# RWKV chunks on TensorE: two sequences to a product through zero-padded 64x64 left factors, the padding made by scaled ScalarE copies and GpSimd masks

## Chip, cores and metric

One Trainium2 chip, one of its cores. The metric is the time of one execution on the device in microseconds (us); the shown time of the kernel before is the median of three runs, 2763.22 us (2762.61 to 2764.52). Lower is better. All data is float32.

## What is computed

The program runs six layers over x of shape (64, 32, 256): cross attention, an RWKV-7 time mix, a routed feed-forward, linear attention, self attention, and a second routed feed-forward, with a layer norm before each. The change touches the time mix alone. Its heart, for 64 sequences of 32 tokens and 4 heads of N = 64 channels:

```python
def rwkv7_op(r, w, k, v, a, b):
    decay = jnp.exp(-jnp.exp(w))
    S0 = jnp.zeros((Bq, H, N, N), r.dtype)
    def step(S, inp):
        rt, wt, kt, vt, at, bt = inp
        sa = jnp.einsum('bhij,bhj->bhi', S, at)
        S = S * wt[:, :, None, :] + sa[:, :, :, None] * bt[:, :, None, :] + vt[:, :, :, None] * kt[:, :, None, :]
        yt = jnp.einsum('bhij,bhj->bhi', S, rt)
        return (S, yt)
    _, y = jax.lax.scan(step, S0, (rs, ws, ks, vs, as_, bs))
```

r, k, v, the decay w, a and the gate g are projections of the token-shifted input; `out = (y * gn_scale + gn_offset + bonus) * g @ W_o` is added to x.

## The kernel before

`rwkv` works in chunk form: the recurrence over the 32 tokens of one sequence becomes products of 32x32 matrices. A loop of 4 blocks (`Fori(0, NBLK)` on each engine) takes 512 tokens, that is 16 sequences, at a time; its instructions are one body that each engine runs four times. The order of the work is written out by hand, engine by engine, and tied by semaphores.

A block has two parts. In the projection part TensorE makes 19 products of 512 columns (`PROJ`, L1025) into a ring of 6 PSUM banks, and ScalarE copies each one out (L1152 to L1173); TensorE reuses a bank only when ScalarE has emptied it (`proj_out`), and the norms `ns0`, `ns1` also wait for ScalarE's squares of k. VectorE mixes, takes the reciprocal of the norms, scans the log decays and makes the factors B, K and AR.

The second part, the chain, works on two halves u = 0, 1 of 8 sequences each, in turn. An array tile `[P, 8, ...]` holds 8 (pair, head) entries a; its 128 partitions are 4 sequences (`SPG`) of 32 tokens, so `rows(s)` is one sequence's 32 partitions. In order on TensorE (`halves(stages)`, each stage for u = 0 then u = 1):

- `s_b`, `s_k` (L1041): factor products, masked by VectorE (L1275) into `mrb` and `akrk`; VectorE also starts the inverse `invT` (L1280, L1282) and its 32x32 transpose `inv` (L1284).
- `s_xv` (L1065): akrk times the tokens' v, copied by ScalarE to `xs` (L1183).
- four levels l of a blockwise triangular inverse: `s_w(l)` (L1081) multiplies `eT[u][l]`, the masked `mrb` that GpSimd makes at L972, with `inv`; ScalarE copies the result to `ew` (L1188); `s_t(l)` (L1095) multiplies `invT` and `ew`; VectorE adds it to `inv` (L1293) and transposes (L1295), or at the last level adds to `invT` (L1297).
- `s_u` (L1107): invT times xs, copied to `us` (L1193). `s_y` (L1119, L1124): the output y, taken out by VectorE (L1306).

Each of these products has a 32-row left factor and there are 64 per stage for the two halves together (128 in `s_y`). After `s_y` VectorE gates (L1312, L1313) and TensorE multiplies with `Wo` (L1141).

GpSimd builds all masks once, before its loop (L922 to L957), ending with `merge_c`, and then signals `masks_ready`, for which VectorE waits just ahead of the scan (L1233). A float32 product is two weight-load and matmul pairs in the trace.

## Time and profile before

| | us |
|---|---|
| median of 3 runs | 2763.22 |
| the profiled execution's own time | 2770.36 |
| its span in the trace | 2768.6 |
| PE busy, share of the span | 2218.8 (80%) |
| DVE busy | 1553.0 (56%) |
| ACT busy | 1053.9 (38%) |
| POOL busy | 731.3 (26%) |
| mean granted TensorE clock, share of full speed | 0.877 |

PE is TensorE, PEld its weight loads, DVE VectorE, ACT ScalarE, POOL GpSimd. The time mix lies between about 1073 and 1477 us of the span, in four blocks of some 99 us. How busy an engine is over the whole span says little of this stage; it is read from its own stretch. A granted clock of 1.00 is 2.4 GHz and 0.50 is 1.2 GHz.

### The profile page before, as it was taken

How to read it: one execution, taken by the hardware profiler on the slowest of the kernel's cores; microseconds unless marked ns; L12 is line 12 of the kernel's file. 1: busy time of each engine (PE TensorE's matmuls, PEld its weight loads, DVE VectorE, ACT ScalarE, POOL GpSimd, SP SyncE). 2: the span in 40 equal slices, each digit the busy share in tenths (PEclk: the TensorE clock that was granted, in tenths of full speed). 3: DMA queues.
4: the chain of work that ended last, by engine and by line, in shares of the span. 5: the costliest groups of instructions: out<-in, count | busy, mean ns of one | idle time of the engine just before them, and what ended most of it. 6: DMA issues, size and time to landing. Idle time of an engine off the chain costs nothing. (4 is left out here: it accounts for less than half of the span.)

```text
span 2768.6 us, 69948 instructions
## 1 busy us (share of the span) xinstructions
PE 2218.8 (80%) x27686; PEld 1811.3 (65%) x27686; DVE 1553.0 (56%) x3199; ACT 1053.9 (38%) x2328; POOL 731.3 (26%) x708
## 2 busy tenths in 40 slices
PE   3899999999999996677664659963999997854795
PEld 2788888888888873444542537743999996543573
DVE  4676776777676665465455623344556554446624
ACT  1565555666555563133031013321444443212032
POOL 1222222222222223110011553321333333211432
PEclk7999999999999998677576779986999998857897
DMA  4100000000000000000004623342222221005234
GB/s 143 32 16 16 21 20 16 20 20 16 16 21 20 16 9 23 4 2 2 4 3 174 184 89 100 105 136 80 66 68 65 64 64 38 2 4 179 80 104 139
DMA packets 100372, 150.87 MB, mean 54 GB/s; under 512 B 16186, under 2 KB 68328, under 8 KB 97770
## 3 DMA queue, kind: packets, MB, share of 16 engines
q1 hardware_dynamic: 88746, 122.09, 15.4%
q0 software_dynamic: 10752, 25.25, 2.5%
q8 instruction: 133, 2.18, 0.3%
q10 hardware_dynamic: 704, 1.05, 0.2%
q14 instruction: 37, 0.30, 0.0%
HBM read 103.01 MB, written 49.47 MB: 55 GB/s over the span
## 5 line engine op out<-in xcount | busy, mean ns | idle before, releaser
L395 POOL TENSOR_TENSOR xm_cxl<-xm_cx,xm_cxh 128x512 fp32r<-128x512 f32 x64 | 81.8, 1279 | 655.1 <-ACT xm_cxh L567 655.1
L429 PE MATMUL xm_KA<-xa_wkvh,xm_cxh 128*128 128x512 f32 x512 | 212.1, 414 | 17.4 <-POOL xm_cxl L395 16.3
L628 ACT ACTIVATE xm_pr<-xm_sm,xm_neg 128x257 f32<-128x257 f32 x256 | 128.9, 505 | 216.6 <-DVE xm_neg L725 216.6
L429 PE MATMUL xm_KA<-xa_wkvh,xm_cxl 128*128 128x512 f32 x512 | 203.0, 397 | 0.0
L429 PE MATMUL xm_KA<-xa_wkvl,xm_cxh 128*128 128x512 f32 x512 | 202.9, 396 | 0.0
L2585 POOL TENSOR_TENSOR lm_cxl<-lm_cx,lm_cxh 128x512 fp32r<-128x512 f32 x64 | 82.6, 1291 | 255.3 <-DVE lm_cxh L2803 255.3
L764 DVE TENSOR_TENSOR xm_oT<-xm_S,xa_bv 128x512 f32<-128x512 f32 x64 | 44.3, 692 | 152.7 <-PE xm_S L539 152.7
L539 PE MATMUL xm_S<-xm_pT,xm_V 128*128 128x128 f32 x1024 | 128.2, 279 | 0.0
L390 POOL TENSOR_TENSOR xm_krs<-xm_kss,main_neg_half 128x8 f32<-128x8 f32 x64 | 104.8, 1638 | 80.6 <-DVE xm_kss L669 80.6
L539 PEld LDWEIGHTS xm_S<-xm_pT,xm_V 128*128 128x128 f32 x1024 | 120.4, 193 | 5.2 <-issue 5.2
L429 PEld LDWEIGHTS xm_KA<-xa_wkvh,xm_cxh 128*128 128x128 f32 x512 | 97.0, 189 | 40.5 <-POOL xm_cxl L395 16.5
L551 PE MATMUL xm_KA<-xa_wo,xm_oT 128*128 128x256 f32 x512 | 117.3, 382 | 0.8 <-DVE xm_oT L764 0.8
L2010 POOL DMA_INDIRECT dram_f_outs<-q_yo,q_xg x80 | 77.9, 974 | 135.3 <-DVE q_yo L2099 133.1
L2813 DVE TENSOR_SCALAR lm_kp<-lm_KP 128x1024 f32<-128x1024 f32 x64 | 78.4, 1224 | 62.3 <-PE lm_KP L2644 62.1
L429 PEld LDWEIGHTS xm_KA<-xa_wkvh,xm_cxl 128*128 128x128 f32 x512 | 97.0, 189 | 23.0
L429 PEld LDWEIGHTS xm_KA<-xa_wkvl,xm_cxh 128*128 128x128 f32 x512 | 97.1, 190 | 21.6
L2028 PE MATMUL q_pu<-r_w,q_xT 128*128 x320 | 109.1, 464 | 0.0
L2106 DVE TENSOR_TENSOR q_hid<-q_pu,q_gate 128x176 f32<-128x176 f32 x80 | 27.3, 341 | 140.6 <-ACT q_gate L2076 139.2
L551 PEld LDWEIGHTS xm_KA<-xa_wo,xm_oT 128*128 128x128 f32 x512 | 94.8, 190 | 14.8 <-DVE xm_oT L764 1.0
L656 DVE TENSOR_TENSOR xm_kb<-xm_KA,xa_bk 128x512 f32<-128x512 f32 x128 | 88.1, 688 | 24.4 <-PE xm_KA L429 22.4
L528 PE MATMUL xm_KA<-main_ident,xm_pr 128*128 128x128 f32 x512 | 74.0, 277 | 28.8 <-ACT xm_pr L632 25.5
L2808 DVE TENSOR_TENSOR lm_vx<-lm_VP,la_maskT 128x512 f32<-128x512 f32 x64 | 44.3, 692 | 93.6 <-PE lm_VP L2617 93.6
(465 smaller groups left out, 6281.3 us busy)
## 6 DMA issues: line engine op xcount, KB each, us to landing
dram_f_rows<-r_blank SPq DMA_DIRECT2D x16, 1028.0 KB, 11.6
q_xg<-dram_f_rows SPq DMA_DIRECT2D x128, 128.5 KB, 2.2
xm_cx<-in_ctxT SPq DMA_DIRECT2D x64, 256.0 KB, 2.7
lm_cx<-in_ctxT SPq DMA_DIRECT2D x64, 256.0 KB, 3.2
lm_v<-dram_la_v_last SPq DMA_DIRECT2D x64, 136.0 KB, 3.3
r_w<-in_f_W SPq DMA_DIRECT2D x6, 1408.0 KB
q_back<-dram_f_outs SPq DMA_DIRECT2D x16, 512.0 KB, 4.4
q_back<-dram_f_outs SPq DMA_DIRECT2D x16, 256.0 KB, 4.0
```

What stands on the lines that cost most here:

```text
L390: pool.tensor_tensor(krs[:, :], kss[:, :], neg_half[:, 0:2 * NKV], ALU.pow).then_inc(krs_ready, 1)
L395: pool.tensor_tensor(cxl[k][:, :, :], cx[k][:, :, :], cxh[k].bitcast(F32)[:, :, :], ALU.subtract).then_inc(cx_cut, 1)
L429: mm = pe.matmul(out, a, b, start=(i == 0), stop=(i == len(flat) - 1))
L528: mm = pe.transpose(KA[h][:, (j * 2 + t) * P:(j * 2 + t + 1) * P], pr[:, 2 * h + j, t * P:(t + 1) * P], ident[:, :])
L539: mm = pe.matmul(S[1][:, o], V[i % 2][:, t, o], pT[:, j, t, :], start=(j == 0 and t == 0), stop=(j == NKV - 1 and t == 1), skip_group_chec ...
L551: pe.matmul(KA[1][:, 0:D], oT[:, h, :], wo[:, h, :], start=(h == 0), stop=False)
L628: act.activation(pr[:, j, :], sm[:, j, :], ACT.Exp, bias=neg[:, j:j + 1], accum_out=tot[:, j:j + 1]).then_inc(exp_out, 1)
L656: dve.tensor_tensor(kb[k][:, t * NKV:(t + 1) * NKV, :], KA[t][:, :].rearrange("p (h c) -> p h c", h=NKV), bk[:, :].rearrange("p (h c) -> p ...
L2010: pool.indirect_dma_start(back_to, bass.IndirectOffsetOnAxis(ap=xg[n % NX].bitcast(U32)[:, D:D + 1], axis=0), yo[n % NY][:, :], None, boun ...
L2028: mm = pe.matmul(pu[n % 2][:, 0:2 * HID0], xT[n % 2][:, c, :], w13[:, c, bass.ds(e, 1), :].rearrange("p o f -> p (o f)"), start=(c == 0), ...
L2585: pool.tensor_tensor(cxl[k][:, :, :], cx[k][:, :, :], cxh[k].bitcast(F32)[:, :, :], ALU.subtract).then_inc(cx_cut, 1)
L2813: dve.tensor_scalar(kp[:, 2:4, :, :, :].rearrange("p r t h f -> p r (t h f)"), KP[:, 2:4, :], 0.0, None, ALU.max).then_inc(kp_out_v, 1)
```

## The change

In the chain the left factor of a product (the stationary one) is made 64x64: for two neighbouring sequences, g = 0, 1 picks partitions 64g to 64g+63 (`both(g)`), and the tile has a second index o = 0, 1 of column groups. Column group o holds the data of the rows that belong to sequence o of the pair and zero elsewhere, so that one product serves two sequences: 32 products per stage in place of 64. In the second half of the y stage, and at the last level, the padded tile is the moving factor.

- `side[:, o]` is 1 on the rows of sequence o and 0 on the others. ScalarE makes the padded tiles `invT2` (each level), `akrk2` and `rb2` by copies with `scale=side`, two per tile, and at the last level `ew2` in place of `ew`. It therefore waits for `masks_ready` before its loop.
- GpSimd's `merge_c` becomes `[P, 2, SQ]` with `side` multiplied in, and its eight operations per block that make `eT` write 512 elements per partition in place of 256. `eT` now lies in tiles that the chain no longer reads (`T["L"]`, `T["Lx"]`, `T["lw"]`, `norm`).
- `s_w(0)` goes ahead of `s_xv`. A wait of TensorE before the Wo products (`y_out[1]`) is dropped, and y uses two PSUM banks of four.

The core of the diff:

```diff
-        merge_c = [sc.sb(f"merge_c{n}", [P, SQ]) for n in LEVELS]
+        merge_c = [sc.sb(f"merge_c{n}", [P, 2, SQ]) for n in LEVELS]
+        side = sc.sb("side", [P, 2])
...
-        eT = [[sc.sb(f"eT{u}_{l}", [P, RH * 2, SQ]) for l in range(len(LEVELS))] for u in range(2)]
+        invT2, ew2, rb2 = ([sc.sb(f"{n}{u}", [P, RH * 2, 2, SQ]) for u in range(2)] for n in ("invTp", "ewp", "rbp"))
+        akrk2 = [sc.sb(f"akrkp{u}", [P, RH * 2, 2, 2, SQ]) for u in range(2)]
+        done = (T["L"], T["Lx"], T["lw"], norm)
+        eT = [[done[2 * u + l // 2][:, l % 2, :].rearrange("p (a o k) -> p a o k", o=2, k=SQ) for l in range(len(LEVELS))] for u in range(2)]
...
+                ch.link(pool.tensor_tensor(side[:, 0:1], up_incl[:, SQ - 1:SQ], up_incl[:, 3 * SQ - 1:3 * SQ], ALU.add))
+                ch.link(pool.tensor_scalar(side[:, 1:2], side[:, 0:1], -1.0, 1.0, ALU.mult, ALU.add))
                 for l in range(NL):
-                    compact(merge_c[l][:, :], merge[l])
+                    compact(merge_c[l][:, 0, :], merge[l])
+                    ch.link(pool.tensor_scalar(merge_c[l][:, 1, :], merge_c[l][:, 0, :], side[:, 1:2], None, ALU.mult))
+                    ch.link(pool.tensor_scalar(merge_c[l][:, 0, :], merge_c[l][:, 0, :], side[:, 0:1], None, ALU.mult))
...
-                            pool.tensor_tensor(eT[u][l][:, :, :], mrb[u][:, :, 0, :], every(merge_c[l]), ALU.mult).then_inc(e_ready[u], 1)
+                            pool.tensor_tensor(eT[u][l][:, :, :, :], mrb[u][:, :, 0:1, :].to_broadcast([P, NA, 2, SQ]),
+                                               merge_c[l][:, :, :].unsqueeze(1).to_broadcast([P, NA, 2, SQ]), ALU.mult).then_inc(e_ready[u], 1)
...
-                        pe.wait_ge(g_out[u], b * 2 + 2)
+                        pe.wait_ge(ak_padded[u], (b + 1) * 2)
                         pe.sem_inc(pe_passed, 1)
                         for a in range(NA):
                             j, h = of(a)
-                            for s in range(SPG):
-                                mm = pe.matmul(bank[u][rows(s), 1, a * RN:(a + 1) * RN], akrk[u][rows(s), a, 0, :],
-                                               vtok[rows(s), 2 * u + j, h * RN:(h + 1) * RN], start=True, stop=True)
+                            for g in range(2):
+                                mm = pe.matmul(bank[u][both(g), 1, a * RN:(a + 1) * RN], flat(akrk2[u][both(g), a, 0, :, :]),
+                                               vtok[both(g), 2 * u + j, h * RN:(h + 1) * RN], start=True, stop=True)
...
-                                    mm = pe.matmul(small(u, 2)[rows(s), a, :], eT[u][l][rows(s), a, :], inv[u][rows(s), a, :],
+                                for g in range(2):
+                                    mm = pe.matmul(small(u, 2)[both(g), a, :], flat(eT[u][l][both(g), a, :, :]), inv[u][both(g), a, :],
...
-                            pe.wait_ge(w_out[u], b * NL + l + 1)
-                            pe.wait_ge(turn_out[u], b * NL + l + 1)
+                            pe.wait_ge(w_out[u], b * (NL + 1) + l + 1 + l // (NL - 1))
+                            pe.wait_ge(inv_padded[u], (b * NL + l + 1) * 2)
                             pe.sem_inc(pe_passed, 1)
                             for a in range(NA):
-                                for s in range(SPG):
-                                    left, right = (invT, ew) if l < NL - 1 else (ew, invT)
-                                    mm = pe.matmul(small(u, 3)[rows(s), a, :], left[u][rows(s), a, :], right[u][rows(s), a, :],
-                                                   start=True, stop=True)
+                                for g in range(2):
+                                    if l < NL - 1:
+                                        mm = pe.matmul(small(u, 3)[both(g), a, :], flat(invT2[u][both(g), a, :, :]), ew[u][both(g), a, :],
+                                                       start=True, stop=True)
+                                    else:
+                                        mm = pe.matmul(bank[u][both(g), 3, a * 2 * SQ:(a + 1) * 2 * SQ], flat(ew2[u][both(g), a, :, :]),
+                                                       flat(invT2[u][both(g), a, :, :]), start=True, stop=True)
...
-                                mm = pe.matmul(bank[u][rows(s), 0, a * RN:(a + 1) * RN], invT[u][rows(s), a, :], xs[u][rows(s), a, :],
+                            for g in range(2):
+                                mm = pe.matmul(bank[u][both(g), 0, a * RN:(a + 1) * RN], flat(invT2[u][both(g), a, :, :]), xs[u][both(g), a, :],
...
+                        pe.wait_ge(rb_padded[u], (b + 1) * 2)
+                        pe.sem_inc(pe_passed, 1)
                         for c in range(CH):
                             for j in range(2):
-                                at = (2 * c + j) * SQ
-                                for s in range(SPG):
+                                at = (2 * c + j) * 2 * SQ
+                                for g in range(2):
                                     for q in range(2):
-                                        pe.matmul(bank[u][RN * q:RN * q + RN, s, at:at + SQ], us[u][rows(s), 4 * q + 2 * j + c, :],
-                                                  mrb[u][rows(s), 4 * q + 2 * j + c, 1, :], start=True, stop=False)
-                                for s in range(SPG):
+                                        pe.matmul(bank[u][RN * q:RN * q + RN, g, at:at + 2 * SQ], us[u][both(g), 4 * q + 2 * j + c, :],
+                                                  flat(rb2[u][both(g), 4 * q + 2 * j + c, :, :]), start=True, stop=False)
+                                for g in range(2):
                                     for q in range(2):
                                         h = 2 * c + q
-                                        mm = pe.matmul(bank[u][RN * q:RN * q + RN, s, at:at + SQ],
-                                                       vtok[rows(s), 2 * u + j, h * RN:(h + 1) * RN],
-                                                       akrk[u][rows(s), 4 * q + 2 * j + c, 1, :], start=False, stop=True)
+                                        mm = pe.matmul(bank[u][RN * q:RN * q + RN, g, at:at + 2 * SQ],
+                                                       vtok[both(g), 2 * u + j, h * RN:(h + 1) * RN],
+                                                       flat(akrk2[u][both(g), 4 * q + 2 * j + c, 1, :, :]), start=False, stop=True)
...
-                    stages = [s_b, s_k, s_xv]
-                    for l in range(NL):
+                    stages = [s_b, s_k, s_w(0), s_xv, s_t(0)]
+                    for l in range(1, NL):
                         stages += [s_w(l), s_t(l)]
...
-                        if j == 0:
-                            pe.wait_ge(y_out[1], b + 2)
...
+                act.wait_ge(masks_ready, 1)
...
+                    def pad_inv(l):
+                        def go(u):
+                            act.wait_ge(turn_out[u], b * NL + l + 1)
+                            for o in range(2):
+                                act.activation(invT2[u][:, :, o, :], invT[u][:, :, :], ACT.Copy, scale=side[:, o:o + 1]).then_inc(inv_padded[u], 1)
+                        return go
+                    def pad_ak(u):
+                        act.wait_ge(g_out[u], b * 2 + 2)
+                        for o in range(2):
+                            act.activation(akrk2[u][:, :, :, o, :], akrk[u][:, :, :, :], ACT.Copy, scale=side[:, o:o + 1]).then_inc(ak_padded[u], 1)
+                    def pad_rb(u):
+                        act.wait_ge(g_out[u], b * 2 + 1)
+                        for o in range(2):
+                            act.activation(rb2[u][:, :, o, :], mrb[u][:, :, 1, :], ACT.Copy, scale=side[:, o:o + 1]).then_inc(rb_padded[u], 1)
...
-                            act.activation(ew[u][:, :, :], small(u, 2), ACT.Copy).then_inc(w_out[u], 1)
+                            act.wait_ge(w_ready[u], (b * NL + l + 1) * 2)
+                            if l < NL - 1:
+                                act.activation(ew[u][:, :, :], small(u, 2), ACT.Copy).then_inc(w_out[u], 1)
+                            else:
+                                for o in range(2):
+                                    act.activation(ew2[u][:, :, o, :], small(u, 2), ACT.Copy, scale=side[:, o:o + 1]).then_inc(w_out[u], 1)
...
-                    halves([s_xv] + [s_w(l) for l in range(NL)] + [s_u])
+                    stages = [pad_inv(0), pad_ak, s_w(0), s_xv]
+                    for l in range(1, NL):
+                        stages += [pad_inv(l), s_w(l)]
+                        if l == 1:
+                            stages.append(pad_rb)
+                    halves(stages + [s_u])
...
-                                dve.tensor_tensor(invT[u][:, :, :], invT[u][:, :, :], small(u, 3), ALU.add).then_inc(t_out[u], 1)
+                                dve.tensor_tensor(invT2[u][:, :, :, :], invT2[u][:, :, :, :],
+                                                  bank[u][:, 3, :].rearrange("p (a o k) -> p a o k", o=2, k=SQ), ALU.add).then_inc(t_out[u], 1)
```

TensorE's chain in one turn of the loop, before (tiles: `rwkv_facAR`, `facB`, `facK` are the factors, `bank` is PSUM; x64 are the 64 products of both halves):

```order
L1041 MATMUL rwkv_bank<-rwkv_facAR,rwkv_facK 32x64 x64
L1065 MATMUL rwkv_bank<-rwkv_vtok,rwkv_akrk 32x64 x64
L1072 ISA
L1081 MATMUL rwkv_bank<-rwkv_inv,rwkv_eT_0 32x32 x64
L1095 MATMUL rwkv_bank<-rwkv_ew,rwkv_invT 32x32 x64
L1072 REGISTER_ALU
L1081 MATMUL rwkv_bank<-rwkv_inv,rwkv_eT_1 32x32 x64
L1095 MATMUL rwkv_bank<-rwkv_ew,rwkv_invT 32x32 x64
```

and with the change (`akrkp`, `invTp` are the padded tiles; `TL` and `Tlw` now hold `eT` of halves 0 and 1):

```order
L1062 MATMUL rwkv_bank<-rwkv_facAR,rwkv_facK 32x64 x64
L1093 ISA
L1102 MATMUL rwkv_bank<-rwkv_inv,rwkv_TL 64x32 x16
L1102 MATMUL rwkv_bank<-rwkv_inv,rwkv_Tlw 64x32 x16
L1081 REGISTER_ALU
L1086 MATMUL rwkv_bank<-rwkv_vtok,rwkv_akrkp 64x64 x32
L1110 ISA
L1111 REGISTER_ALU
L1116 MATMUL rwkv_bank<-rwkv_ew,rwkv_invTp 64x32 x32
```

The product for xv now stands behind the first w, and every stage after the factors has 32 products, 64 columns wide on the left.

ScalarE at the end of the projection part and in the first levels, before:

```order
L1179 ACTIVATE rwkv_mix_k<-rwkv_TLx 128x1024
L1182 REGISTER_ALU
L1183 ACTIVATE rwkv_xs<-rwkv_bank 128x512 x2
L1187 ISA
L1188 ACTIVATE rwkv_ew<-rwkv_bank 128x256 x2
```

and with the change:

```order
L1204 ACTIVATE rwkv_mix_k<-rwkv_TLx 128x1024
L1208 ISA
L1210 ACTIVATE rwkv_invTp<-rwkv_invT,rwkv_side 128x8x32 x4
L1214 ISA
L1216 ACTIVATE rwkv_akrkp<-rwkv_akrk,rwkv_side 128x16x32 x4
L1229 REGISTER_ALU
L1231 ACTIVATE rwkv_ew<-rwkv_bank 128x256 x2
L1224 REGISTER_ALU
L1225 ACTIVATE rwkv_xs<-rwkv_bank 128x512 x2
L1208 REGISTER_ALU
L1210 ACTIVATE rwkv_invTp<-rwkv_invT,rwkv_side 128x8x32 x4
L1229 REGISTER_ALU
```

ScalarE now has four copies of `invT` and four of `akrk` ahead of the first `ew`, and from then on four copies of `invT` ahead of each level's `ew`, in one queue: the `ew` of half 0 stands behind the copies of `invT` of half 1.

## Rows read from the trace of the kernel before

**Rows 1.** Windows, the chain of blocks 1 and 2: length, busy us per engine, clock, DMA share
```profile
1117.50:1168.70 51.20, 30.81 (x1792) 28.17 (x1792) 15.69 (x31) 5.46 (x12) 6.28 (x8) 0.58 0.02 5
1216.60:1268.70 52.10, 31.25 (x1792) 28.58 (x1792) 15.77 (x31) 5.46 (x12) 6.28 (x8) 0.57 0.02 4
```

**Rows 2.** Timeline, TensorE in block 1: start, length, line, count, [idle before <-releaser]
```profile
1125.91 3.42 PE L1065 MATMUL rwkv_bank<-rwkv_vtok,rwkv_akrk 32*32 32x64 f32 x128 [1.59 <-DVE rwkv_akrk L1275]
1131.15 1.06 PE L1095 MATMUL rwkv_bank<-rwkv_ew,rwkv_invT 32*32 32x32 f32 x72
1134.22 0.69 PE L1095 MATMUL rwkv_bank<-rwkv_ew,rwkv_invT 32*32 32x32 f32 x56 [2.02 <-issue]
1134.86 0.95 PE L1081 MATMUL rwkv_bank<-rwkv_inv,rwkv_eT 32*32 32x32 f32 x70
1137.63 1.01 PE L1081 MATMUL rwkv_bank<-rwkv_inv,rwkv_eT 32*32 32x32 f32 x58 [1.82 <-issue]
...
1153.37 1.08 PE L1095 MATMUL rwkv_bank<-rwkv_invT,rwkv_ew 32*32 32x32 f32 x63
...
1167.46 0.31 PE L1124 MATMUL rwkv_bank<-rwkv_akrk,rwkv_vtok 32*64 32x32 f32 x1 [1.83 <-issue]
...
1168.15 0.49 PE L1124 MATMUL rwkv_bank<-rwkv_akrk,rwkv_vtok 32*64 32x32 f32 x15
```

**Rows 3.** DMA queues in the stretch 1117 to 1171: packets, MB, share
```profile
q8 instruction: 14, 0.23, 1.8%
```

**Rows 4.** Windows of the chain and of another stage (1577.6), columns as in rows 1
```profile
1225.10:1228.10 3.00, 3.00 (x120) 3.00 (x124) 0.44 (x1) 0.60 (x1) 1.41 (x3) 0.52 0.02 5
1228.10:1234.60 6.50, 3.14 (x266) 2.79 (x256) 0.87 (x2) 1.36 (x3) 0.00 (x0) 1.00 0.01 3
...
1438.00:1440.00 2.00, 1.83 (x127) 1.83 (x126) 0.66 (x2) 0.00 (x0) 0.00 (x0) 0.50 0.03 8
...
1577.60:1594.60 17.00, 14.62 (x80) 11.97 (x79) 10.66 (x16) 1.79 (x3) 12.87 (x14) 1.00 0.26 92
```

**Rows 5.** Instructions of tile bank: duration ns min/median/max, first and last start
```profile
L1081 PEld LDWEIGHTS rwkv_bank<-rwkv_inv,rwkv_eT x2048: 101/152/154, 1129.1 to 1450.3; 32*32 32x32 f32 x187
L1119 PEld LDWEIGHTS rwkv_bank<-rwkv_mrb,rwkv_us x512: 173/222/227, 1161.8 to 1464.8; 32*64 32x64 f32 x171
```

**Rows 6.** Groups by line and form, TensorE: busy us, mean ns of one
```profile
L2644 PE MATMUL lm_KP<-la_kf,lm_kT 32*128 32x128 f32 x2048 | 75.1, 283 | 0.0
L551 PE MATMUL xm_KA<-xa_wo,xm_oT 128*128 128x256 f32 x512 | 117.3, 382 | 0.8 <-DVE xm_oT L764 0.8
```

**Rows 7.** Timeline, VectorE in block 1
```profile
1120.31 0.67 DVE L1275 TENSOR_TENSOR rwkv_mrb<-rwkv_bank,rwkv_up_both 128x512 f32<-128x512 f32 x1
...
1132.05 0.42 DVE L1293 TENSOR_TENSOR rwkv_inv<-rwkv_inv,rwkv_bank 128x256 f32<-128x256 f32 x1 [5.69 <-PE rwkv_bank L1095]
1132.51 0.45 DVE L1295 STREAM_TRANSPOSE rwkv_invT<-rwkv_inv 128x256 f32<-128x256 f32 x1
```

**Rows 8.** Timeline, ScalarE in block 1
```profile
1086.47 0.60 ACT L1159 ACTIVATE rwkv_Tk<-rwkv_bank 128x512 f32<-128x512 f32 x1 [14.12 <-PE rwkv_bank L1025]
...
1135.73 0.38 ACT L1188 ACTIVATE rwkv_ew<-rwkv_bank 128x256 f32<-128x256 f32 x1 [3.93 <-PE rwkv_bank L1081]
```

**Rows 9.** Timeline, GpSimd in block 1
```profile
1091.15 0.32 POOL L953 TENSOR_SCALAR rwkv_up_both<-rwkv_up_both 128x32 f32<-128x32 f32 x1
...
1098.17 0.58 POOL L930 TENSOR_TENSOR rwkv_merge_c<-rwkv_merge_c,rwkv_merge 128x32 f32<-128x32 f32 x2
...
1112.65 3.57 POOL L968 TENSOR_TENSOR rwkv_facK<-rwkv_Tk,rwkv_mix_w 128x512 f32<-128x512 f32 x2 [3.35 <-ACT rwkv_mix_w L1176]
1121.06 6.28 POOL L972 TENSOR_TENSOR rwkv_eT<-rwkv_mrb,rwkv_merge_c 128x256 f32<-128x256 f32 x8 [4.83 <-DVE rwkv_mrb L1275]
```

**Rows 10.** Timeline, TensorE: first norm product and Wo products of block 1
```profile
1092.51 1.98 PE L1025 MATMUL rwkv_bank<-rwkv_Ttmp,rwkv_head_ones 128*128 128x512 f32 x4
...
1171.31 6.39 PE L1141 MATMUL rwkv_bank<-rwkv_Wo,rwkv_Tkk 128*128 128x256 f32 x16 [2.67 <-DVE rwkv_Tkk L1313]
```

More of the change, by code:

```diff
@@ L862, in rwkv @@
         o_added = sc.sem("o_added")
-        g_ready, g_out, pair_step, t_ready, t_out, turn_out, e_ready, w_ready, w_out, xv_ready, xv_out, u_ready, u_out, y_ready, y_out = (
+        g_ready, g_out, pair_step, t_ready, t_out, turn_out, e_ready, w_ready, w_out, xv_ready, xv_out, u_ready, u_out, y_ready, y_out, inv_padded, ak_padded, rb_padded = (
             [sc.sem(f"{n}{u}") for u in range(2)] for n in
             ("g_ready", "g_out", "pair_step", "t_ready", "t_out", "turn_out", "e_ready", "w_ready", "w_out",
-             "xv_ready", "xv_out", "u_ready", "u_out", "y_ready", "y_out"))
+             "xv_ready", "xv_out", "u_ready", "u_out", "y_ready", "y_out", "inv_padded", "ak_padded", "rb_padded"))
         HALVES = (slice(0, BLK // 2), slice(BLK // 2, BLK))
@@ L874, in rows, with both @@
             return slice(SQ * q, SQ * q + SQ)
+        def both(g):
+            return slice(2 * SQ * g, 2 * SQ * (g + 1))
         def of(a):
@@ L883, in every, with flat @@
             return mask[:, :].unsqueeze(1).to_broadcast([P, NA, SQ])
+        def flat(m):
+            return m.rearrange("p o k -> p (o k)")
         def small(u, i):
@@ L1179, in _ @@
                     act.activation(mix["k"][:, :, :], T["Lx"][:, :, :], ACT.Exp, scale=DECAY).then_inc(exp_ready, 1)
+                    def pad_inv(l):
[12 more added lines that the diff above has]
+                            act.activation(rb2[u][:, :, o, :], mrb[u][:, :, 1, :], ACT.Copy, scale=side[:, o:o + 1]).then_inc(rb_padded[u], 1)
                     def s_xv(u):
-                        act.wait_ge(xv_ready[u], (b + 1) * SPG)
+                        act.wait_ge(xv_ready[u], (b + 1) * 2)
                         act.activation(xs[u][:, :, :], bank[u][:, 1, :].rearrange("p (a n) -> p a n", n=RN), ACT.Copy).then_inc(xv_out[u], 1)
@@ L1290, in go @@
                         def go(u):
-                            dve.wait_ge(t_ready[u], (b * NL + l + 1) * SPG)
+                            dve.wait_ge(t_ready[u], (b * NL + l + 1) * 2)
                             if l < NL - 1:
```

11 lines of the change are left out of this document (4 added, 7 removed).

## The prediction, made before the changed kernel had run

> **What bounds the stage now.** I read the windows first, then TensorE's timeline, then the DMA queues. Only the time mix changes, so only its stretch counts. In each of its four blocks the chain of small products takes 51.2 to 52.1 us, and TensorE is busy for 31 of them, at a granted clock of 0.57 to 0.58; VectorE is busy for 16 us and ScalarE for 5.5 [rows 1]. No engine is full, so something else paces it.
>
> The timeline shows what. TensorE runs 56 + 70 matmuls, stops with nothing waited for ("issue"), runs on, and stops again [rows 2]. The restarts stand at 1134.22 and 1137.63, and the last of the chain at 1167.46: from 1134.22 to it are nine steps, so 33.24 / 9 = 3.69 us each. Each run is some 128 weight-load and matmul pairs, that is 256 instructions, and the stop comes 8 to 12 pairs behind a hand-over from half 0 to half 1, at a place that drifts, so no semaphore makes it. Between 1117 and 1171 an instruction queue brings 14 packets of 0.23 MB together [rows 3], 16 KB each; the chain has 1792 pairs [rows 1], and 1792 / 128 is 14. I read this as: TensorE waits for its own instructions, one packet per 3.69 us. 14 packets at that pace are 51.7 us.
>
> By the Trainium skill, "Runtime: NRT & Kernel Launch", section on instruction fetch mechanics, instructions come in 16 KiB blocks of 256 and the fetch hides behind the issue of the current block. The block size agrees with the trace [rows 3]; that it hides does not, since the issue gaps are 2.02 and 1.82 us [rows 2]. What it would mean here is a rival below.
>
> **What the change does to the chain.**
>
> - *Pairs.* Factor products stay at 256 pairs. All the rest halves: 1536 pairs to 768. So 1024 pairs, 8 packets, 29.5 us of supply at 3.69. Supply alone would save 22 us per block; now other things come into view.
> - *Price of a 64x64 pair.* The trace has none that sits alone on two tiles of the array. Now, at half clock, 127 pairs of 32x32 take 1.83 us, 13 ns apart less the last one's length [rows 4]: four run at once, so each takes 52 ns of its tile. The y products have a 64-column left factor, and their weight load is 222 ns in place of 152 [rows 5]. 65 of them go from 1167.46 to 1168.64 [rows 2]: less 0.29 us, 13.9 ns apart, on eight tiles, so 111 ns of a tile: the load of 64 columns sets it, not the 32 columns that stream. Two tiles at once make 56 ns per pair at half clock, 28 at full. Lower bound: 13 ns, if the spacing is the sequencer's. Upper bound at full clock: 75.1 us / 2048 = 37 ns, the spacing of four row tiles with 128 columns [rows 6]. I take 29 at full clock, nearest to the y row: 32 pairs, 0.93 us per half and stage.
> - *Clock.* Three us of solid work (3.00 of 3.00 busy) lift it from 0.52 to 1.00, and it falls after 6.5 us that are only 48% busy [rows 4]. Elsewhere 14.62 us busy of 17.00 hold 1.00 [rows 4]. With 56 ns per pair at half clock TensorE would be busy nearly always, so it rises; then it is busy 3.7 of every 4.0 us, so it stays. I take full clock from the xv stage on.
> - *Start.* GpSimd's eight masks took 6.28 us for 256 elements each, 0.79 apiece; 512 elements took 3.57 / 2 = 1.79 beside a busy VectorE [rows 9]. Between 0.79 (below that nothing) and 1.79 I take 1.5. w(0) of half 1 needs the fifth mask: 1121.06 + 7.5 = 1128.6. Then w and two xv stages, 2.8 us, and ScalarE's queue: t(0) starts near 1131.8, against 1131.15 now [rows 2]: 0.7 us later. ScalarE's padding of akrk (two copies of about 0.5 each half) hides under the wait for the masks; if the masks cost nothing more it would cost 1 us itself.
> - *Levels.* Both halves of t 1.86, drain 0.24, VectorE add and transpose 0.42 + 0.45 [rows 7], ScalarE's two pads of half 1 0.66 and then ew of half 0 0.38, priced as today's ew [rows 8]: 4.0 us from t to t, against 7.38 (two packets). What is late is the transpose of half 1, since ew of half 0 stands behind its padding in ScalarE's queue. The third step has one more ew copy: 4.3. So t(3) starts at 1131.8 + 12.3 = 1144.1 in place of 1153.37 [rows 2].
> - *Tail.* From t(3) to the end of y is 15.3 us now (1153.37 to 1168.64). After: t 1.86, drain and a 512-element add 0.9 [rows 7], u for half 1 and its copy 1.8, y for half 1 and its last products 1.3, one packet wait 1.1: 7.0 us. The pads of rb lie under level 1. End: 1151.1. The chain is 33.6 us; against 51.6, the mean of the two rows, 18.0 saved.
> - *Wo products.* 16 pairs took 6.39 us at about half clock [rows 10]; at full clock 256-column pairs take 117.3 / 512 = 229 ns [rows 6], so 3.7. Between 0 and 2.7 saved; I count 1.5, as the clock may fall behind y. The dropped wait is on work that VectorE does anyway ahead of the gating: nothing.
>
> **What it does once.** ScalarE now waits for the masks. They end at 1098.17 + 0.58 = 1098.75, and ten more small operations at 0.32 with 0.08 between [rows 9] (two narrower) make it 1102.6. ScalarE's first copy was at 1086.47 [rows 8], so 16.1 us late. TensorE can't go beyond the fourth product: the norm product that began at 1092.51 [rows 10] waits for the six copies of k, 3.6 us, to 1106.2, 13.7 late, and after that idle time it restarts at half clock. VectorE's reciprocal, scan and factors follow it. I take 15.5 us, between 10 and 17; blocks 2 to 4 don't see it.
>
> **Sum.** 4 x (18.0 + 1.5) = 78 saved, 15.5 lost: 62.5. The profiled execution took 2770.36, its span 2768.6, so it goes to 2707.9; the median of the runs is 7.1 lower, 2763.22, and gives 2700.7.
>
> **Rivals.**
>
> - *Load and product share a tile* (faster, less). By the Trainium skill, "TensorE: Matmul & The Clock Gate", part 3, a weight load overlaps a running product only if its row group differs. If, with only two row groups, the next load waits for its own group's product, a pair costs (56 + 27) / 2 = 41 ns at full clock for w and t, 55 for xv and u. Today's 52 ns per tile, where load and product are about that each, speak against it [rows 4]. The chain becomes some 40.5 us: 4 x 12.5 - 15.5, so 2728. A clock that falls and rises between levels (7.2 us at half, 4.0 at full, 5.4 mean) lands there too. Together 0.17.
> - *TensorE stays at half clock* (slower). Each level then holds 128 pairs. At 56 ns it is 7.2 us, no gain, and the chain breaks even with the once-paid 15.5 when it is 47.7 long, near 55 ns. At 60 ns, with the extra of wide tiles, it is 52: 4 x 0.4 + 15.5 = 17 slower, 2780. For it: 0.57 today. Against it: solid work lifted the clock [rows 4]. 0.07.
> - *The stops belong to the hand-overs of stages*, not to instruction count (slower). This is what is left if fetch hides as the cited section has it. The 14 stages stay, each 3.69 us, and only the start and the mask wait change: 4 x 0.7 + 15.5 = 18, 2781. Against it: the drift of the stop and 14 packets for 14 x 128 pairs. 0.04.
> - *Nearly nothing*: clock partly half, about 4 us per block gained and paid back by the start. 0.02, 2763.
>
> **Numbers.** Main case 0.70, 2701, itself from 2680 (28 ns, masks at 1.28, Wo in full, start 12) to 2725 (37 ns). The range must take in the second case with a partly low clock: 2680 to 2745, which leaves out the slower cases and some of the fast end. A measurement here can tell about 0.2%, 5.5 us, from no change. Faster 0.87, same 0.03, slower 0.10.
>
> **What would show it.** Eight instruction packets in a chain of 32 to 36 us; clock 0.8 or more in it; w matmuls 28 to 30 ns apart with no issue gaps over 1 us in the levels; ew waiting for the pads of half 1; wide masks of 1.3 to 1.8 us; the first norm product of block 1 near 1106. It would be wrong if the chain still had gaps of 2 us at each stage, or if the spacing were 55 ns with clock 0.50.

## The result and the profile after

The changed kernel takes 2741.64 us, median of 5 runs (2733.48 to 2748.33); the kernel before, on the same chip, 2762.61 (2757.38 to 2764.52). The ratio is 0.9923, 95% interval 0.9899 to 0.9947. So it is faster by 21 us where 62 were forecast: the direction holds, the time lies inside the range, and two thirds of the gain are missing. The profiled execution took 2743.35 us with a span of 2741.6, against 2770.36 and 2768.6 before: 27.0 us in the trace. So 35.5 of the 41 us between 2700.7 and 2741.64 can be looked for in the trace; the rest is that the profiled execution before lay 7.1 us over its median, and this one 1.7.

Where they lie: GpSimd's first operation of the layer norm behind the time mix starts at 1448.67 in place of 1480.45, so the time mix itself gave 31.8 us; the stages behind it took 4.8 more. From TensorE's timeline (first facB product to the last y product):

| block | chain before | chain after | forecast |
|---|---|---|---|
| 1 | 51.12 us | 39.76 us | 33.6 us |
| 2 | 51.91 | 41.78 | 33.6 |
| 3 | 51.14 | 41.79 | 33.6 |
| 4 | 50.77 | 38.81 | 33.6 |
| sum | 204.9 | 162.1 | 134.4 |

42.8 us came out of the chains, 3.6 out of the Wo products (5.41 us in every block, against 6.39 [rows 10], 5.91, 6.43 and 6.49), and the start of block 1's chain moved from 1117.52 to 1132.74, 15.2 later. 42.8 + 3.6 - 15.2 is 31.2 of the 31.8.

The windows of the changed kernel (length, busy us and count of TensorE's matmuls, its weight loads, VectorE, ScalarE, GpSimd, granted clock, DMA share, GB/s): two chains, then two stretches inside block 2's.

```profile
1132.70:1172.50 39.80, 32.28 (x1024) 31.39 (x1024) 18.28 (x31) 16.98 (x38) 10.57 (x8) 0.70 0.01 4
1218.60:1260.10 41.50, 34.55 (x1021) 33.88 (x1024) 17.89 (x31) 17.08 (x38) 10.57 (x8) 0.63 0.01 3
1236.00:1243.60 7.60, 7.06 (x230) 6.98 (x228) 3.25 (x8) 5.22 (x13) 0.00 (x0) 0.95 0.01 2
1243.60:1257.00 13.40, 13.40 (x257) 13.40 (x255) 3.32 (x7) 5.15 (x13) 0.00 (x0) 0.50 0.01 4
```

Against [rows 1], 1792 pairs became 1024 and GpSimd's masks 10.57 us in place of 6.28. The clock is the surprise: 0.95 over 7.6 us at the start of the levels, and then 0.50 over 13.40 us in which TensorE is busy all of the time. The DMA queues in block 1's chain show eight instruction packets where [rows 3] had 14:

```profile
q8 instruction: 8, 0.13, 1.2%
```

TensorE's timeline in block 2 (start, length, line, count, idle before and what ended it):

```profile
1218.59 0.85 PE L1062 MATMUL rwkv_bank<-rwkv_facAR,rwkv_facB 64*32 64x64 f32 x64 [1.80 <-DVE rwkv_facAR L1311]
...
1229.23 1.92 PE L1102 MATMUL rwkv_bank<-rwkv_inv,rwkv_TL 64*64 64x32 f32 x32 [4.47 <-DVE rwkv_akrk L1326]
1230.93 1.93 PE L1102 MATMUL rwkv_bank<-rwkv_inv,rwkv_Tlw 64*64 64x32 f32 x32
1232.63 3.69 PE L1086 MATMUL rwkv_bank<-rwkv_vtok,rwkv_akrkp 64*64 64x64 f32 x64
1236.08 2.32 PE L1116 MATMUL rwkv_bank<-rwkv_ew,rwkv_invTp 64*64 64x32 f32 x64
1238.22 1.12 PE L1102 MATMUL rwkv_bank<-rwkv_inv,rwkv_TL 64*64 64x32 f32 x32
1239.15 1.12 PE L1102 MATMUL rwkv_bank<-rwkv_inv,rwkv_Tlw 64*64 64x32 f32 x32
1240.81 2.06 PE L1116 MATMUL rwkv_bank<-rwkv_ew,rwkv_invTp 64*64 64x32 f32 x64 [0.54 <-ACT rwkv_ew L1231]
1242.67 1.23 PE L1102 MATMUL rwkv_bank<-rwkv_inv,rwkv_TLx 64*64 64x32 f32 x32
1243.65 1.95 PE L1102 MATMUL rwkv_bank<-rwkv_inv,rwkv_norm 64*64 64x32 f32 x32
1245.36 3.66 PE L1116 MATMUL rwkv_bank<-rwkv_ew,rwkv_invTp 64*64 64x32 f32 x64
1248.78 1.95 PE L1102 MATMUL rwkv_bank<-rwkv_inv,rwkv_TLx 64*64 64x32 f32 x32
1250.48 1.95 PE L1102 MATMUL rwkv_bank<-rwkv_inv,rwkv_norm 64*64 64x32 f32 x32
1252.19 3.71 PE L1119 MATMUL rwkv_bank<-rwkv_invTp,rwkv_ewp 64*64 64x64 f32 x64
```

The L1116 and L1119 rows are t of level 0, 1, 2, 3; the L1102 rows behind each are the two halves of the next w. From the start of t(0), the 2 us stops of [rows 2] are gone. What paces the levels can be read off the lengths. At full clock a half's 32 products take 0.93 us (1238.22 to 1239.15), at half clock 1.70 (1229.23 to 1230.93). So the same level is 1236.08 to 1240.81, 4.7 us with the 0.54 pause for ew; 4.55 in the second, where the clock falls within; and 6.83 in the third (1245.36 to 1252.19), all at half clock. With two packets a level was 7.38: a level at half clock gives back nearly the whole gain. In block 1 the clock fell later, within w of level 3, and there a pause of 0.53 stands ahead of the third t as well.

The start is on VectorE's and GpSimd's timelines. VectorE:

```profile
1222.54 1.36 DVE L1333 TENSOR_TENSOR rwkv_invT<-rwkv_invT,rwkv_ident_c 128x256 f32<-128x256 f32 x1
...
1224.99 1.53 DVE L1331 TENSOR_TENSOR rwkv_invT<-rwkv_mrb,rwkv_pair_c 128x256 f32<-128x256 f32 x1
1226.56 1.36 DVE L1333 TENSOR_TENSOR rwkv_invT<-rwkv_invT,rwkv_ident_c 128x256 f32<-128x256 f32 x1
...
1228.32 1.25 DVE L1326 TENSOR_TENSOR rwkv_akrk<-rwkv_bank,rwkv_up_both 128x512 f32<-128x512 f32 x2
```

GpSimd, the first two of its eight masks, and ScalarE:

```profile
1222.13 2.90 POOL L992 TENSOR_TENSOR rwkv_TL<-rwkv_mrb,rwkv_merge_c 128x512 f32<-128x512 f32 x2 [4.83 <-DVE rwkv_mrb L1326]
```

```profile
1102.90 0.60 ACT L1184 ACTIVATE rwkv_Tk<-rwkv_bank 128x512 f32<-128x512 f32 x1 [30.59 <-POOLq L979]
...
1238.46 1.84 ACT L1210 ACTIVATE rwkv_invTp<-rwkv_invT,rwkv_side 128x256 f32<-128x256 f32 x4 [1.50 <-DVE rwkv_invT L1346]
1240.21 0.64 ACT L1231 ACTIVATE rwkv_ew<-rwkv_bank 128x256 f32<-128x256 f32 x2
```

The first three of these VectorE operations, of 256 elements on SBUF operands, last about as long as a mask beside them; before, with masks of 0.79, they took 0.83, 0.46 and 0.83 (starts 1220.64, 1222.56 and 1223.06), so 2.13 us came on. akrk, for which w(0) waits 4.47 us, stands behind them. ScalarE's four pads take 1.84 us, 0.46 apiece, and ew of half 0 stands behind all four: that is the pause of 0.54 before t(1). The first ScalarE row is the wait for the masks that is paid once, 16.4 us later than [rows 8].

### The profile page after: what moved, and what is told of

Its sections match the earlier page's. It is cut to its first block and busy times, and to the rows that moved or that the text cites. A ratio compares the mean times of both kernels' runs of the same rounds, so it can differ in the third digit from the quotient of the medians.

```text
span 2741.6 us, 63981 instructions
## 1 busy us (share of the span) xinstructions
PE 2236.0 (82%) x24614; PEld 1832.0 (67%) x24614; DVE 1561.2 (57%) x3199; ACT 1098.8 (40%) x2432; POOL 751.9 (27%) x718
## 5 line engine op out<-in xcount | busy, mean ns | idle before, releaser
L764 DVE TENSOR_TENSOR xm_oT<-xm_S,xa_bv 128x512 f32<-128x512 f32 x64 | 44.3, 691 | 153.5 <-PE xm_S L539 153.5
L429 PEld LDWEIGHTS xm_KA<-xa_wkvh,xm_cxh 128*128 128x128 f32 x512 | 97.0, 189 | 40.4 <-POOL xm_cxl L395 16.4
```

The lines of the kernel that those rows point to most:

```text
L429: mm = pe.matmul(out, a, b, start=(i == 0), stop=(i == len(flat) - 1))
```

## The experiments

The runs were made in three batches, each with the kernel before beside it: e1, e2, e3 and e5 (2762.65 us for the kernel before), then e4, c13, c123 and c1234 (2777.04), then the changed kernel again, c134, c1234 again and hold (2766.11). So across batches only ratios are compared. The changed kernel's ratio is 0.9923 above (0.9899 to 0.9947) and 0.9904 (0.9888 to 0.9919) in the last batch. "Sum" is that of the four chains in the one profiled execution, 162.1 us in the changed kernel and 163.1 when it ran again; a single chain can vary by 3 us between executions of one kernel (36.2 and 33.0 for block 2 of c1234) with the place where the clock falls.

**1. e1_wait_late: ScalarE waits for the masks only where it uses them.**

```diff
-                act.wait_ge(masks_ready, 1)
                 with act.Fori(0, NBLK) as b:
...
+                    act.wait_ge(masks_ready, 1)
                     stages = [pad_inv(0), pad_ak, s_w(0), s_xv]
```

> The changed kernel, with ScalarE's wait for the masks moved from ahead of its loop to just ahead of the first padding copy. Theory: that wait alone makes block 1 start its chain at 1132.7 instead of 1117.5; with it moved, ScalarE's first copy is back near 1086.5, the first norm product near 1092.5 and the chain of block 1 starts near 1117.5. Time 14 to 15 us under the changed kernel, about 2727; the chains stay at 39 to 42 us. Rival: GpSimd's longer preparation also holds VectorE's scan (it waits for the same signal, now at 1102.6 and not needed before 1104.4) or the chain, and only part comes back: under 8 us.

2729.39 us, ratio 0.9879 (0.9861 to 0.9897). ScalarE's first copy is back at 1085.94 and block 1's chain starts at 1117.61, 15.1 us sooner. The mechanism and its size in the trace are shown. The sum of the chains is 166.6, 4.5 more than in the changed kernel (block 1 has 41.3 for 39.8, block 4 has 41.8 for 38.8): in both blocks the clock fell sooner, which takes back a part. In ratios the edit is worth 12 us against the changed kernel's 0.9923 and 7 against its 0.9904, where 14 to 15 were expected.

**2. e5_half_before: is it the instructions, or the hand-overs?** The kernel before, with half of the products of xv, w, t, u and y left out (two sequences of four, so half of the output is not computed), and the waits to match. The same cut stands in each of the five stages; one is shown.

```diff
-                            for s in range(SPG):
+                            for s in (0, 2):
...
-                        act.wait_ge(xv_ready[u], (b + 1) * SPG)
+                        act.wait_ge(xv_ready[u], (b + 1) * 2)
```

> The kernel BEFORE with half of the products of xv, w, t, u and y left out (two sequences of four, so half of the output is not computed): still 32x32 factors and the same stages, waits and copies. It has 1024 pairs per block. Theory (instruction supply): 8 packets at 3.69 us, a chain of about 30 to 32 us, pauses of about 2 us still every 128 pairs but now every second hand-over. Rival (pauses belong to the hand-overs of stages): the pauses stay at each stage and the chain stays near 51 us. With this the time is near 2763 - 4 x 20 = 2683 under the first, 2763 under the rival.

2700.21 us in a single run, 17 above the 2683 expected; chains 33.82, 34.26, 34.26 and 34.52, where 30 to 32 were expected. TensorE in block 2, then the instruction packets of that chain:

```profile
1209.20 1.95 PE L1081 MATMUL rwkv_bank<-rwkv_inv,rwkv_eT 32*32 32x32 f32 x64
1210.93 1.93 PE L1095 MATMUL rwkv_bank<-rwkv_ew,rwkv_invT 32*32 32x32 f32 x64
1212.64 1.93 PE L1081 MATMUL rwkv_bank<-rwkv_inv,rwkv_eT 32*32 32x32 f32 x64
1214.34 1.93 PE L1095 MATMUL rwkv_bank<-rwkv_ew,rwkv_invT 32*32 32x32 f32 x64
1216.05 0.33 PE L1081 MATMUL rwkv_bank<-rwkv_inv,rwkv_eT 32*32 32x32 f32 x4
1216.90 1.81 PE L1081 MATMUL rwkv_bank<-rwkv_inv,rwkv_eT 32*32 32x32 f32 x60 [0.53 <-issue]
```

```profile
q8 instruction: 8, 0.13, 1.4%
```

All hand-overs are still there, with dependencies of the same kind, and the chain is 17 us shorter with 8 packets for 14. So instruction supply was the bound of the kernel before, and the rival that laid the stops to the hand-overs falls. The pauses shrank to 0.53, 0.16 and 0.24 us rather than staying near 2: a level's 128 pairs now take 3.4 us of array time at half clock, almost the 3.69 of a packet, so there is little left to wait for.

The run shows a second thing. At half clock 64 pairs of 32x32 on two tiles take 1.71 us (1210.93 to 1212.64), 26.7 ns a pair; in the changed kernel 32 pairs of 64x64 take 1.70, 53 ns a pair. Both load 2048 columns of left factor (64 x 32, 32 x 64) on two tiles. But e5 does half of the work. In the kernel before, four tiles work at once, and 127 pairs take 1.83 us at half clock [rows 4]; a stage of the changed kernel, both halves, takes 3.4. Padding halved the instructions, and it doubled the time that the array needs for a stage, as two tiles now load what four loaded.

**3. e3_act_order: per half, pads and then ew.**

```diff
-                        stages += [pad_inv(l), s_w(l)]
+                        def pad_and_w(u, pad=pad_inv(l), out=s_w(l)):
+                            pad(u)
+                            out(u)
+                        stages.append(pad_and_w)
```

> The changed kernel with ScalarE's order per level changed from pads of half 0, pads of half 1, ew 0, ew 1 to pads 0, ew 0, pads 1, ew 1. Theory: TensorE's 0.54 us pause ahead of each t stage at full clock is ew 0 standing behind the pads of half 1; it goes, and a level at full clock takes 3.8 us in place of 4.45. With no pause the clock may also hold longer. 0.6 x 2 to 3 levels: 1.5 to 2 us per block, 6 to 8 us in all, up to 15 if the clock holds. Rival: pads of half 1, now behind ew 0, delay the t stage of half 1 by as much: no change within 3 us.

2729.55 us, ratio 0.9871 (0.9849 to 0.9894); chains 36.41, 36.17, 37.75, 39.13, sum 149.5. TensorE in block 2, and the window of that block from the rise of the clock to the end of y:

```profile
1234.78 1.11 PE L1102 MATMUL rwkv_bank<-rwkv_inv,rwkv_TL 64*64 64x32 f32 x32
1235.71 1.11 PE L1102 MATMUL rwkv_bank<-rwkv_inv,rwkv_Tlw 64*64 64x32 f32 x32
1236.64 2.04 PE L1116 MATMUL rwkv_bank<-rwkv_ew,rwkv_invTp 64*64 64x32 f32 x64
1238.51 1.11 PE L1102 MATMUL rwkv_bank<-rwkv_inv,rwkv_TLx 64*64 64x32 f32 x32
```

```profile
1233.20:1251.50 18.30, 17.59 (x637) 17.07 (x633) 7.42 (x16) 11.04 (x27) 0.00 (x0) 1.00 0.02 4
```

No pause before t, and a level is 3.73 us (1234.78 to 1238.51), which is 128 pairs at 29.1 ns. The clock held through all the levels and y in blocks 1 and 2 (1.00 over the 18.3 us above, with 64x64 products alone) and fell inside the levels in blocks 3 and 4. So part of the 12.6 us between 162.1 and 149.5 is clock.

**4. e2_fill: five unused wide products before w(0).** They stand in the 4.47 us in which TensorE waits anyway.

```diff
+                    def fill(u):
+                        if u == 0:
+                            pe.wait_ge(g_out[0], b * 2 + 1)
+                            for _ in range(5):
+                                pe.matmul(bank[0][:, 0, 256:512], ident[:, :], W["Wo"][:, 0, :], start=True, stop=True)
+
-                    stages = [s_b, s_k, s_w(0), s_xv, s_t(0)]
+                    stages = [s_b, s_k, fill, s_w(0), s_xv, s_t(0)]
```

> The changed kernel with five extra 128x128 by 256-column products behind s_k, while TensorE waits for VectorE's mask of akrk; their result is never read. Theory (clock): the padded products are priced right at full clock (29 ns a pair) and cost 53 at half; the fill lifts the clock, so w(0) takes 0.93 us per half in place of 1.70 and xv 1.86 in place of 3.45: the chains shorten by 3 to 3.4 us each there, and more if the levels also stay at full clock; 10 to 20 us in all, 2722 to 2732. Rival (weight loads bound whatever the clock, or the clock falls again at once because the padded products do not hold it): the w and xv stages stay near 53 ns a pair, or what is gained there is lost in the levels; time within 5 us of the changed kernel or above it by the 3 us per block that the fill takes.

2732.99 us, ratio 0.9900 (0.9883 to 0.9918); chains 36.01, 39.10, 38.67, 38.63, sum 152.4. In block 2 (each product of 128 rows is recorded as two):

```profile
1222.19 4.59 PE L1160 MATMUL rwkv_bank<-rwkv_Wo,main_ident 128*128 128x256 f32 x10
1226.71 1.12 PE L1102 MATMUL rwkv_bank<-rwkv_inv,rwkv_TL 64*64 64x32 f32 x32
...
1228.60 2.06 PE L1086 MATMUL rwkv_bank<-rwkv_vtok,rwkv_akrkp 64*64 64x64 f32 x64
...
1238.44 1.96 PE L1102 MATMUL rwkv_bank<-rwkv_inv,rwkv_norm 64*64 64x32 f32 x32
```

w(0) and xv run at full clock, 0.96 and 1.89 us in place of 1.70 and 3.45, as the theory has it. But half clock is back within the levels, half a w stage sooner than without the fill. So w(0) and xv were slow for the idle time ahead of them. It is not shown that the products in the gap have to be wide: in the changed kernel the clock rose behind 7.5 us of 64x64 products alone, from 1229.23 on. The levels are slow for another reason, and this run does not give it. Nor does the time tell the fill from nothing: 0.9900 lies within both intervals of the changed kernel. Only the sum of the chains, 152.4, does.

**5. e4_mask_order: GpSimd makes the level 0 masks of both halves first, and the rest only once VectorE has masked akrk of half 1.**

```diff
-                    for u in range(2):
+                    for l, u in [(0, 0), (0, 1)] + [(l, u) for l in range(1, NL) for u in range(2)]:
                         pool.wait_ge(g_out[u], b * 2 + 1)
-                        for l in range(NL):
+                        if l == 1 and u == 0:
+                            pool.wait_ge(g_out[1], b * 2 + 2)
```

> The changed kernel with GpSimd's eight masks in another order: level 0 of both halves first, and levels 1 to 3 only when VectorE has masked akrk of half 1. Theory (VectorE's 256-element operations beside a wide mask last as long as the mask, 1.36 and 1.53 us in place of 0.83 and 0.45): fewer of them meet a mask, so akrk is masked up to 1.1 us sooner per block and the first w product starts by as much sooner, 9.5 to 10 us behind the chain's start in place of 10.6; 2 to 4 us in all. Rival: the stretched operations are the ones beside the level 0 masks, which stay, or the later masks now make w(1) wait: no gain, or a loss of 1 us per block.

2740.77 us, ratio 0.9875 (0.9860 to 0.9890); chains 40.22, 38.68, 38.68, 38.68, sum 156.3. VectorE, then TensorE's first w of block 2, then GpSimd's mask:

```profile
1226.40 0.42 DVE L1333 TENSOR_TENSOR rwkv_invT<-rwkv_mrb,rwkv_pair_c 128x256 f32<-128x256 f32 x1
```

```profile
1229.53 1.92 PE L1104 MATMUL rwkv_bank<-rwkv_inv,rwkv_TL 64*64 64x32 f32 x32 [3.08 <-DVE rwkv_akrk L1328]
```

```profile
1226.45 1.49 POOL L994 TENSOR_TENSOR rwkv_Tlw<-rwkv_mrb,rwkv_merge_c 128x512 f32<-128x512 f32 x1 [1.42 <-DVE rwkv_mrb L1328]
```

The operation that took 1.53 us when it started 0.01 us behind a mask takes 0.42 where it starts 0.05 us ahead of one (the Tlw row above). w(0) starts 9.5 us behind the chain's start (1220.01) in place of 10.6. What stretched this operation was GpSimd's mask; the two that still start beside one (L1335) still take 1.36. The start gives 1.1 us a block, as expected; the rest of the 5.8 us between 162.1 and 156.3 is clock. The time alone shows little: 0.9875 and the changed kernel's 0.9904 have intervals that touch.

**6. The parts together.** The digits are those of the labels e1 to e4: c13 has the late wait and the ScalarE order, c123 adds the fill, c1234 the mask order too; c134 has all but the fill.

> The changed kernel with both the late wait for the masks and the new order of ScalarE's pads. Theory: the two are in different places and add up: 15 from the start of block 1, and chains of 36 to 39 us in place of 39 to 42, together 24 to 30 under the changed kernel, 2712 to 2718. Rival (the gain of the new order was a lucky phase of the clock): the chains come back to 40 to 42 and the time is near 2727.

> c13 and the five extra wide products behind s_k. Theory: full clock from w(0) on takes 3.4 us from each chain, and with no pause in the levels the clock holds through them more often: chains of 33 to 35 us, near the 33.6 forecast, 2700 to 2708. Rival (the padded products do not hold the clock by themselves, whenever it rose): the clock falls one or two levels sooner, as it did with the extra products alone, and the chains stay at 36 to 38 us, 2710 to 2716.

> c123 and the new order of GpSimd's masks. Theory: another 0.5 to 1 us per block, since TensorE's first w waits for akrk; 2 to 4 us under c123. Rival: the five extra products, which now end later than akrk is masked, stand in the way, or the masks of level 1 come late: no gain.

> The late wait, the new ScalarE order and the new mask order, without the extra wide products behind s_k. Theory: the wide products earn their gain through the clock alone; without them w(0) and xv run at half clock again, 1.7 and 3.4 us, and the chains are 36 to 38 us where they were 33 to 36: 6 to 12 us over c1234. Rival (the clock rises behind s_k anyway in most blocks): within 3 us.

> The best version so far, again, on the chip of the three above. Theory: 0.976 of the kernel before, 0.002 either way, and 1.6% under the changed kernel on the same chip.

> The changed kernel unaltered, beside the versions below on one chip. Theory: its ratio to the kernel before is the one first measured, 0.992 within 0.003. Rival (its clock falls at other places in each execution): its trace has chains of another pattern, between 38 and 42 us each, and the ratio moves by some thousandths.

| kernel | ratio to before | 95% | sum of chains |
|---|---|---|---|
| c13 | 0.9791 | 0.9777 to 0.9804 | 153.5 us |
| c123 | 0.9767 | 0.9754 to 0.9780 | 142.3 |
| c1234 | 0.9758 | 0.9745 to 0.9772 | 137.0 |
| changed kernel again | 0.9904 | 0.9888 to 0.9919 | 163.1 |
| c134 | 0.9809 | 0.9796 to 0.9822 | 145.3 |
| c1234 again | 0.9759 | 0.9741 to 0.9776 | 131.9 |

The last three are of one batch: c1234 takes 2695.77 us there, the changed kernel 2738.60, so 1.6% less; it also beats the kernel before by 2.4%. Without the fill it is 2713.23: the unused products are worth 17.5 us, where 6 to 12 were expected, and 13.4 of them are in the chains of these two executions (c1234's first execution had a sum of 137.0, so 5 of the 13.4 may be the execution's). The gains of e1 and e3 add up: 0.9879 x 0.9871 / 0.9923 is 0.9827, and c13 has 0.9791, though its chains sum to 153.5 where e3's alone were 149.5. c123's chains of 32.7, 39.4, 33.8 and 36.5 us meet neither its theory (33 to 35) nor its rival (36 to 38). The mask order adds little to c123: the intervals of 0.9767 and 0.9758 overlap. The windows of c1234's four chains in its second run:

```profile
1118.10:1149.80 31.70, 27.90 (x1034) 26.35 (x1034) 17.08 (x31) 16.50 (x38) 10.40 (x8) 0.95 0.02 5
1195.90:1229.00 33.10, 30.85 (x1034) 28.35 (x1034) 17.11 (x31) 16.76 (x38) 10.38 (x8) 0.83 0.02 4
1274.80:1308.10 33.30, 29.47 (x1034) 27.89 (x1034) 17.14 (x31) 16.53 (x38) 10.38 (x8) 0.90 0.02 4
1353.00:1387.00 34.00, 30.99 (x1034) 28.42 (x1034) 17.08 (x31) 16.78 (x38) 10.38 (x8) 0.85 0.01 4
```

With the clock at 0.83 to 0.95 instead of 0.63 to 0.70 the chain is 31.7 to 34.0 us, about the 33.6 forecast at full clock, though with a start and levels that the other edits made shorter. At this pace the instructions come into view again: TensorE stops for "issue" for 0.23 and 0.28 us within t of levels 1 and 2 in the last of these chains, and once for 1.09 us in c1234's first execution; eight packets at 3.69 us are 29.5.

From t(0) to the last y product of blocks 1 and 2 the same execution has

```profile
1131.40:1149.80 18.40, 17.80 (x647) 17.29 (x643) 7.39 (x16) 11.14 (x27) 4.08 (x4) 1.00 0.02 5
1210.60:1229.00 18.40, 17.78 (x646) 17.26 (x642) 7.42 (x16) 11.15 (x27) 2.67 (x3) 1.00 0.02 4
```

so 64x64 products on two tiles, with no wide one among them, kept full clock for 18.4 us. The granted clock of every chain of every run was read the same way, one chain per block: did the clock, once it had risen near t(0), hold to the last y product?

| runs | ScalarE's order | chains that held it |
|---|---|---|
| changed kernel, again, e1, e2, e4 | as changed, with pauses ahead of t | 0 of 20 |
| e3, c13, c134 | pads and ew by halves | 5 of 12 |
| c123, c1234, c1234 again | the same, with the fill | 7 of 12 |

The fill alone (e2) held it in none of its four, so what goes with a clock that holds is the order without the 0.54 us pauses. It doesn't settle it: the same kernel, c1234, held it in one chain of four in its first execution and in all four in its second.

**7. hold: c1234 and one more unused wide product ahead of each w and t stage of levels 1 to 3.**

```diff
+                    def hold(u):
+                        if u == 0:
+                            pe.matmul(bank[0][:, 0, 256:512], ident[:, :], W["Wo"][:, 0, :], start=True, stop=True)
+
                     for l in range(1, NL):
-                        stages += [s_w(l), s_t(l)]
+                        stages += [hold, s_w(l), hold, s_t(l)]
```

> c1234 with one more unused wide product (128x128 by 256 columns) ahead of each w and each t stage of levels 1 to 3: six per block, each 0.46 us at full clock. Theory (64x64 products on two tiles, however dense, do not hold the clock; wide ones do): the granted clock in the chains goes from about 0.77 to over 0.9; the six cost 2.8 us per block and save up to 1.8 us for each stage pair no longer at half clock, so the time is within 5 us of c1234. Rival (the fall of the clock has nothing to do with which products run): the clock stays near 0.77 and the time is 11 us over c1234.

2697.58 us, ratio 0.9758 (0.9744 to 0.9772), no better than c1234's 2695.77 in the same batch; chains 36.15, 37.13, 36.77, 37.10. The windows of blocks 1 and 2 from w(0) to near the start of t(3), then their whole chains:

```profile
1128.90:1149.70 20.80, 20.80 (x551) 18.22 (x551) 5.50 (x13) 13.70 (x33) 7.38 (x6) 0.99 0.02 4
1209.60:1230.20 20.60, 20.60 (x527) 17.72 (x525) 5.33 (x13) 12.92 (x30) 7.40 (x6) 0.96 0.01 3
...
1119.30:1155.50 36.20, 34.55 (x1046) 30.32 (x1046) 17.16 (x31) 16.87 (x38) 10.38 (x8) 0.86 0.02 4
1199.90:1237.00 37.10, 35.04 (x1046) 30.47 (x1046) 17.07 (x31) 16.99 (x38) 10.39 (x8) 0.85 0.01 4
```

The clock holds from t(0) to the last y product in all four chains. But so it does in c1234's second execution, which has no wide product there, and over whole chains hold has 0.85 or 0.86, between c1234's 0.83 and 0.95 and short of the 0.9 expected. So the run doesn't show that the wide products hold the clock: they had nothing left to mend in the execution they stand beside. Their cost is shown: each adds 0.64 us to the chain, not 0.46, and 24 of them 15.3 us to the sum (147.2 against 131.9). The medians are only 1.8 us apart; what the stages behind the chains made up, no run isolated.

## Why the prediction was right in direction and short by two thirds

- **The bound: right.** 14 packets became 8, the 2 us stops in the levels went, and e5 shows that the count of instructions did it and the hand-overs did not. The section cited there, the Trainium skill's "Runtime: NRT & Kernel Launch" on instruction fetch mechanics, has the fetch hide behind issue; this case's traces agree only in part: where 128 pairs take 3.4 us (e5) or 3.73 (e3) the stops are 0.5 us or less or gone, and where they take some 1.8, in the kernel before [rows 4], TensorE stops for about 2 us per packet [rows 2].
- **Price of a 64x64 pair: right.** 29 ns at full clock (0.93 us per 32, forecast 0.93) and 53 at half (forecast 56). That rules out the sharing of a tile by load and product, with its 41 ns.
- **Clock: the step that failed.** "With 56 ns per pair at half clock TensorE would be busy nearly always, so it rises; then it is busy 3.7 of every 4.0 us, so it stays. I take full clock from the xv stage on." In block 2, w(0) and xv ran at half clock, (1.70 - 0.93) x 2 + 3.45 - 1.86 = 3.1 us; the clock rose near t(0), fell inside w of level 2, and was 0.50 for all of the third step, from t(2) to t(3) (6.83 against 4.3), and into the tail. TensorE was busy for 7.06 of the 7.60 us before the clock fell and wholly busy after, so "busy, so it stays" does not hold. The Trainium skill's "TensorE: Matmul & The Clock Gate", Part 1, has the clock set by how busy TensorE has been. The idle 4.47 us ahead of the slow w(0) agree with that, and the 13.40 us at 0.50, all of them busy, do not. What makes the clock fall in the levels stays open: the pauses of 0.54 ahead of t go with it (it held in 0 of 20 chains with them and in 12 of 24 without them, hold left aside), and the kind of product alone is ruled out, as the same 64x64 products kept 1.00 for 18.4 us in c1234. This is the rival's half sentence "a clock that falls and rises between levels", given 5.4 us a level and 2728: the levels took 4.7, 4.55 and 6.83, 5.4 in the mean.
- **Start: right in length but for the clock, wrong in its cause.** w(0) of half 1 was to start 11.1 us behind the chain's start and started at 12.3, of which 0.8 is the slow w(0) of half 0; t(0) was to start at 14.3 and started at 17.5, of which 3.1 is clock. But the fifth mask, on which the sum rested, was not last: masks took 1.33 us in place of 1.5, and akrk came last, behind VectorE's stretched operations, 2.13 us that had no term. The two errors cancelled.
- **Levels: mis-sized.** A pad of 256 elements is 0.46 us, not 0.33, so four take 1.84, and ew of half 0 waits 0.54 behind them: 4.7 at full clock with the pause, 4.0 forecast. The place was named ("ew of half 0 stands behind its padding"), the size was too small; e3 took it away.
- **Tail: 8.2 us** (1252.19 to 1260.37), forecast 7.0, half clock at its head.
- **Wo products: 0.9 us a block** for a forecast of 1.5; 5.41 / 16 is 338 ns a product, between the two levels.
- **Once-paid wait: right.** 15.2 us for 15.5; the first norm product at 1106.35 for 1106.2; e1 gave it back.

In sum, block 2 is 41.8 for 33.6: start 3.2, levels 3.8 (16.1 from t(0) to t(3) for 12.3), tail 1.2. Of these 8.2, clock is the 3.1 of the start, the 0.55 of the second step, where there is no pause ahead of t(2), and the 2.5 of the third, 6.2 in all, and a part of the tail; the pads' length and ew's place are the 0.7 of the first step. Four blocks miss 27.7 us. The 4.8 us that the stages behind the time mix took longer are not the change's: their code is the same, from that first GpSimd operation to the end they took 1288.2 us in the kernel before (1480.45 to 2768.6), 1292.9 in the changed kernel, and 1286.9 when the changed kernel ran again (1449.87 to 2736.8). Open is why the clock falls at one level in one block, at another in the next, and in some executions not at all. No run took the other parts of the change one by one (w(0) ahead of xv, the dropped wait).
